# Filling the weight ring in halves, with at most two halves in flight

**Profile.** How to read it: one execution, slowest core, us unless ns; L and a number is a source line. 1 busy time by engine, 2 the same in 40 slices (tenths; PEclk the granted TensorE clock), 3 DMA queues, 4 the chain that set the end, 5 groups by cost and what they waited for, 6 DMA issues and landing times.

```text
span 191.2 us, 6417 instructions; the slowest of 8 cores (183.8 to 191.2 us)
## 1 busy us (share of the span) xinstructions
PE 166.8 (87%) x2852; PEld 122.2 (64%) x2852; DVE 117.7 (62%) x281; ACT 53.4 (28%) x129; POOL 30.4 (16%) x49
## 2 busy tenths in 40 slices
PE   4939979897697968899899939879989999999994
PEld 4939968756696957542546926657646576665763
DVE  0583876837888866668999999994160440705201
ACT  3006585213451430122706111123131021221201
POOL 5542697700000010120053000000000000000000
PEclk9996999969999999999999987999888888888888
DMA  4399999999999960100098999999999980000001
GB/s 57 122 261 256 383 347 322 337 339 327 351 314 329 357 244 0 42 11 0 0 287 281 337 310 316 349 322 347 332 345 337 350 306 15 5 0 3 3 0 41
DMA packets 6459, 41.52 MB, mean 217 GB/s; under 512 B 832, under 2 KB 1952, under 8 KB 2240
## 3 DMA queue, kind: packets, MB, share of 16 engines
q1 hardware_dynamic: 6336, 40.92, 65.0%
q0 software_dynamic: 96, 0.20, 0.3%
HBM read 40.92 MB, written 0.20 MB: 215 GB/s over the span
## 4 chain that ended last, share of the span: by engine, by line
PE 64%; DVE 23%; issue 4%; POOL 3%; DMA 3%; ACT 1%; SPq 0%; DVEq 0%; POOLq 0%
PE ps L1309 18%; PE ps L1288 10%; PE ps L1293 6%; PE ps L1124 4%; PE ps L1324 4%; PE ps L1250 4%; PE ps L1135 3%; DVE cwT L986 3%; DMA rows<-rows_dram 3%; DVE hp L974 3%; PE ps L1035 3%; DVE hp L979 2%; PE ps L1144 2%; DVE wf L800 2%; DVE tt L796 2%
## 5 line engine op out<-in xcount | busy, mean ns | idle before, releaser
L1309 PE MATMUL ps<-ring,hT 128*32 128x192 f32 x768 | 38.3, 355 | 1.0 <-issue 0.9
L974 DVE STREAM_TRANSPOSE hp<-ps 128x384 f32<-128x384 f32 x32 | 16.6, 557 | 30.8 <-PE ps L1293 30.7
L1309 PEld LDWEIGHTS ps<-ring,hT 128*32 128x32 f32 x768 | 27.0, 118 | 11.7 <-issue 4.6
L1288 PE MATMUL ps<-ring,xs_high 128*32 128x192 f32 x512 | 27.7, 363 | 5.2 <-DVE hp L974 4.4
L612 ACT ACTIVATE hT<-hp 128x768 f32<-128x768 f32 x16 | 13.5, 845 | 56.0 <-DVE hp L979 56.0
L1288 PEld LDWEIGHTS ps<-ring,xs_high 128*32 128x32 f32 x512 | 17.4, 119 | 13.8 <-issue 8.8
L979 DVE TENSOR_TENSOR hp<-hp,b1c 128x768 f32<-128x768 f32 x16 | 17.1, 1071 | 0.5
L1293 PE MATMUL ps<-ring,xs_low 64*32 64x192 f32 x512 | 16.0, 356 | 0.6 <-issue 0.6
L1124 PE MATMUL ps<-g 64*64 64x80 f32 x288 | 12.9, 240 | 3.2 <-issue 1.8
L986 DVE STREAM_TRANSPOSE cwT<-dw 32x256 f32<-32x256 f32 x32 | 13.9, 436 | 0.6
L1124 PEld LDWEIGHTS ps<-g 64*64 64x64 f32 x288 | 11.4, 139 | 4.4 <-issue 2.3
(11 more groups left out here) (163 smaller groups left out, 207.8 us busy)
## 6 DMA issues: line engine op xcount, KB each, us to landing
ring<-w_dram SPq DMA_DIRECT2D x32, 1152.0 KB, 14.7
phT<-phiT_dram SPq DMA_DIRECT2D x1, 768.0 KB, 8.3
phn<-phi_dram SPq DMA_DIRECT2D x1, 768.0 KB, 10.6
rows<-rows_dram SPq DMA_DIRECT2D x1, 576.5 KB, 5.3
wT<-w_qkvT_dram SPq DMA_DIRECT2D x1, 432.0 KB, 6.5
b1c<-b1T_dram SPq DMA_DIRECT2D x1, 192.0 KB, 3.0
out_dram<-y SPq DMA_DIRECT2D x2, 96.0 KB, 1.7
pT<-w_projT_dram SPq DMA_DIRECT2D x1, 144.0 KB, 10.8
```

Source lines behind the costliest of these rows:

```text
L974: dve.transpose(hp[p % 2][:, e, :], hid(p, e)).then_inc(x_hiddenT, 1)
L1288: mm(hid(p, e)[SL * t:SL * t + SL, HQ * b:HQ * b + HQ], xs_high[:, EP * p + e, b, :], w[:, e, HQ * t:HQ * t + HQ], start=(b == 0), stop=False)
L1309: last = mm(ps[SL * j:SL * j + SL, OUT_BANKS[q % 2], C * b:C * b + C], hT[p % 4][:, e, b, c, :], second_weights(p)[:, e, c, :], start=(c = ...
```

**Old kernel.**

- time, median of 3 runs: 193.22 us (192.3 to 194.94)
- the profiled execution's own time: 192.94 us
- span of its slowest core (core 3): 191.2 us
- spans of the eight cores: 183.8 to 191.2 us
- TensorE matmuls busy: 166.8 us (87%)
- VectorE busy: 117.7 us (62%)
- ScalarE busy: 53.4 us (28%)
- DMA: 41.52 MB, mean 217 GB/s over the span

**Computes.**

```python
slots = jnp.einsum('bld,bles->besd', xn, d_w)
h = jax.nn.gelu(jnp.einsum('besd,edh->besh', slots, w1) + b1[:, None, :], approximate=False)
eo = jnp.einsum('besh,ehd->besd', h, w2) + b2[:, None, :]
...
return jnp.einsum('bkd,blk->bld', eo, c_w)
```

**Patch.** Two half transfers for each buffer.

Each fill becomes two transfers, of the left and the right 1152 columns (576 KB each). Half k of fill n is issued only once half k of fill n-1 has landed. The semaphores are two, one for each half, and count up over all fills, where there were 15. TensorE waits for both halves of a buffer before it uses it.

```diff
-        weights_in = sem_list("weights_in", RING)
+        weights_in = sem_list("weights_in", 2)
...
-        def loaded(place):
-            return weights_in[place % RING], 16 * (place // RING + 1)
+        def loaded(place, k):
+            return weights_in[k], 16 * (place + 1)
...
             def load(n):
                 layer, p = at[n]
-                if layer == 1:
-                    sp.dma_start(first_weights(p), w1[p]).then_inc(weights_in[n % RING], 16)
-                else:
-                    sp.dma_start(second_weights(p), w2[p]).then_inc(weights_in[n % RING], 16)
+                flat = w1[p].rearrange("p a n -> p (a n)") if layer == 1 else w2[p].rearrange("p e c n -> p (e c n)")
+                for k in range(2):
+                    if n > 0:
+                        sp.wait_ge(*loaded(n - 1, k))
+                    part = slice(3 * HID // 2 * k, 3 * HID // 2 * (k + 1))
+                    sp.dma_start(ring[n % RING][:, part], flat[:, part]).then_inc(weights_in[k], 16)
...
-                pe.wait_ge(*loaded(place1(p)))
+                for k in range(2):
+                    pe.wait_ge(*loaded(place1(p), k))
...
-                    pe.wait_ge(*loaded(place2(p)))
+                    for k in range(2):
+                        pe.wait_ge(*loaded(place2(p), k))
```

**Predicted.** The prediction took TensorE's matmuls and VectorE's transposes to set the end, not weight loads. Extra waits (well under 1 us) and a similar possible gain from the shorter queue sum to about zero: 192.8 us, range 188.3 to 196.8 us.

**After the run.** Change in run time: +3.0%.

The changed kernel took 198.57 us (median of 4 runs, 196.98 to 204.26), against 192.76 us for the kernel before, run beside it: a ratio of 1.0299 with a 95% interval of 1.0207 to 1.0391, so it is slower. The 204.26 us are of a run in which the cores of one die had a lower granted clock than the others, and they don't enter the ratio. The profiled execution took 199.48 us; its slowest core (core 1) has a span of 197.8 us, 6.6 us more than the 191.2 us before.

The account below looks back on a forecast made before the run.

Parts of the forecast that it names:

- What bounded the kernel, and what the change could touch: Expert stage: weight loads bound nothing before; 17 refills must land in 88.0 us, so one buffer may take 5.2 us.
- The round trip of one half: Weight transfers: a half alone needs 1.7 us of transfer and about 2 us of start and completion.
- The pace with two halves in flight: Weight refills: two halves in flight bring a buffer every 3.7 to 4 us.
- The slack: End of the refills: they end near 162 us, 20 us before the last expert product starts at 181.84 us.
- The strongest way to the other side: Weight fills: each half takes 5.3 us even beside its neighbour, refills end near 189 us, about 200 us total; chance 0.16.
- The cost of the extra waits: TensorE's first-layer and output calls: 32 more waits, already met, cost well under 1 us.

**Why the prediction was wrong.**

**What bounded the kernel, and what the change could touch: right.** The prediction said that the weight transfers bounded nothing before, and that they would bind if a buffer came less often than every 5.2 us (17 refills in the 88.0 us from the first refill's issue to the last product's start). They came every 91.5 / 17 = 5.4 us, and they bound.

**The round trip of one half: near, in part by luck.** It was put at 3.7 us, 1.7 of transfer and 2 fixed. With one half in flight in the refills, the half landed in 3.9 us (median), and a whole buffer alone in 5.4 us; from these two the parts are rather 1.5 and 2.4 us (an estimate), so the two errors partly cancelled. The Trainium skill, in "DMA: Bandwidth & Descriptors", section "Anatomy of one DMA — SWDGE (gpsimd) path", gives for transfers issued by GpSimd a fixed part of about 2.0 us and a part that grows with the bytes, which by its formula makes 3.4 us for a half and 4.7 us for a whole buffer (an estimate from that page); the transfers here, issued by SyncE, took 3.9 and 5.4 us, somewhat more, and the measurement decides.

**The pace with two halves in flight: this step failed.** The prediction took the round trip of a half as if its neighbour weren't there, and so had two in flight bring a buffer every 3.7 to 4 us. With two, a half took 5.3 us to land in the refills, 1.4 us more than alone, a buffer came every 5.4 us, and the DMA engines stood idle for 28% of the stretch, at 221 GB/s. The main cause of the slowdown is this limit on bytes in flight: the same half transfers, with the same two waits on TensorE but no limit, took 193.61 us, a ratio to the kernel before of 0.9994 (0.9929 to 1.0059); with four halves in flight and nothing else altered the kernel took 190.46 us, with no wait for the ring, at 312 GB/s; with the limit in the last 17 buffers alone it took 200.97 us. A single whole buffer in flight landed in 5.4 us, so the second half in flight bought little over one transfer of both: from 100 to 145 us, 229 GB/s with the two halves against 211 with the whole buffer. What the 1.4 us are spent on stays open. The DMA engines were busy about as long for each half in both cases (47% of the 4.1 us between lone halves and 72% of the 2.7 us between halves with two in flight, 1.9 us each), so the added time is not more work of the engines on a half; no run tells whether a half stands behind its neighbour's transfer or whether the memory answers later when more is under way on the eight cores.

**The slack.** The prediction had the refills end at 162 us, 20 us early. In the kernel before they ended at 159.2 us, 22.6 us early, because the deep queue moved 327 GB/s and a refill came every 3.8 us. At 5.4 us a buffer the 17 refills took 91.5 us and not 65.4, and the 26 us more used up all of this slack.

**The strongest way to the other side: its pace and its time came true, by another mechanism.** The prediction had also worked out what would follow if each half took the 5.3 us that the constant rows, 576.5 KB at the start of the kernel, took to land: 5.3 us for each buffer and about 200 us. 5.4 us and 198.57 us came. But a half alone took 3.9 us, so it was the neighbour in flight that made it 5.3 us, and the agreement with the row is in part chance. It had the first fifteen buffers end near 99 us and the refills near 189 us; the first fifteen were all issued by 88 us, so that the refills began on time, and they ended at 186.03 us. It was given a chance of 0.16.

**The cost of the extra waits, put at well under 1 us: not contradicted.** The kernel with the same extra waits and no limit shows no difference from the kernel before, within an interval of about 1.3 us either way.

**A term that the prediction didn't have: TensorE's clock.** On the slowest cores the last output product took 7.04 us against 4.94 before; 4.4 us of later start and 2.1 us of slower run make up 6.5 of the 6.6 us that the span grew. On seven of the eight cores of the changed kernel the last output product came after a wait for the ring of 3.4 us and more and took 5.6 to 7.0 us; on the eighth it came after 2.6 us and took 4.11 us, the time at full clock. That the waits lowered the clock is not shown by itself, as two cores of the kernel before were granted 0.81 with no such wait.

**What to carry to other kernels.**

A limit on transfers in flight is a limit on bytes in flight: the rate can't be above those bytes over the landing time, and the landing time must be taken with the neighbours in flight, not from a lone transfer (here 3.9 us alone, 5.3 us with one neighbour). Two pieces of 576 KB, 1.18 MB in all, over 5.3 us make 223 GB/s, and 221 were measured over the refills; twice the bytes, as four halves or as two whole buffers, gave 312 to 316. Before a queue is made shallower, work out how much of the kernel's slack comes from the rate that the deep queue gives, and take the lowest pace that a row of the profile shows as a serious case.

**What was not expected of the hardware.**

Two halves in flight, each issued when the one before it of its parity had landed, each took nearly as long to land (5.0 us with the limit in the refills alone, 5.3 us in the changed kernel) as one transfer of both (5.4 us), and kept the DMA engines no more than 72 to 75% busy.

Halving the transfers cost no bandwidth at depth: 325 GB/s in halves and 327 GB/s in whole buffers. The Trainium skill, in "DMA: Bandwidth & Descriptors", section "Measured (HBM→SBUF, 128 partitions, SWDGE, issued from GpSimd)", advises transfers of 1 MiB and more for 75% of the peak. In these runs larger transfers helped where one or two were in flight (141 GB/s with one half and 211 with one whole buffer, 229 with two halves and 316 with two whole buffers) and not with a deep queue.

TensorE's granted clock was 1.00 (2.4 GHz throughout) from 134 to 164 us of the changed kernel, while the engine was busy without a break, and 0.75, between the levels of 1.2 and 2.4 GHz, from 164 to 198 us, in which it stood waiting for the ring for 13 us; its products of 96 matmuls took 5.36 and 7.04 us there, against 4.11 us at full clock. With the limit in the refills alone they took 5.37 and 7.01 us. Two cores of the kernel before were granted 0.81 from 134 us to the end with no wait for the ring, and their products took 4.94 us; what lowered the clock there is open.
